# Pseudo-inverse products across the partition halves, two samples' products alternating, with products of ones at the stage's border

## The diff under test

The first product of a head now goes to the other partition half than its input (`across`), so a sample's matrices change halves with every step. ScalarE writes the scaled copy `cc` to the other half as well, in two operations per sample instead of one, and `gg` is made from `cc` and the bank. The unit of work is one sample's slot instead of a step of four: in slot j TensorE alternates the second products of slot j - 2 with the first products of slot j. The pieces of the group before are spread over the slots. `kept_running` makes products of ones on TensorE in the setup block (12 x 4) and ahead of the first slot (4 x 4). The setup also clears `cc`, and the factor `SC` moves from the last step to the ones of `zr`.

```diff
+        def kept_running(pe, times):
+
+            for _ in range(times):
+                for i in range(4):
+                    pe.matmul(tb[0][:, 128 * i:128 * i + 128], G.ones[:, :], G.ident[:, :], start=True, stop=True)
+
...
+            @block.tensor
+            def _(pe):
+                kept_running(pe, 12)
...
+        LAG = 2
+        across = [(sides[0][1], sides[1][1]), (sides[1][1], sides[0][1])]
...
-        BACK = {"heads": 0, "divide": 0, "o_turn": 1, "project": 2, "add": 2, "norm": 3, "y_turn": 4, "logits": 5, "store": 5}
+        AT = {"project": (0, 2), "heads": (1, 0), "o_turn": (2, 1), "y_turn": (2, 4), "logits": (3, 5),
+              "add": (0, 2), "divide": (1, 0), "norm": (2, 3), "store": (3, 5)}
+
+        def tails(j, use):
+            t, i = divmod(j, SL)
+            return tail(t, AT[use][1]) if AT[use][0] == i else None
+
+        SLOTS = TOTAL * SL
+        END = (TOTAL + STEPS + 3) * SL
...
+                def step_end(x):
+                    t, s = divmod(x, SL)
                     r, k = divmod(t, STEPS)
-                    if r < GROUPS:
-                        for s in range(SL):
-                            dve.wait_ge(Z["a_ps"], SL * t + s + 1)
-                            dve.scalar_tensor_tensor(gg[s][:], w[r % 2][s][:], LINEAR, tiles(b[s]), ALU.mult, ALU.add)\
-                               .then_inc(Z["g"], 1)
-                    for use, what in (("norm", norm), ("store", store), ("divide", divide), ("add", add)):
-                        n = tail(t, BACK[use])
+                    dve.wait_ge(Z["n_ps"], x + 1)
+                    if k < STEPS - 1:
...
+                def cubed(x):
+                    s = x % SL
+                    dve.wait_ge(Z["c"], x + 1)
+                    dve.wait_ge(Z["a_ps"], x + 1)
+                    dve.scalar_tensor_tensor(gg[s][:], cc[s][:], LINEAR / 3.25, tiles(b[s]), ALU.mult, ALU.add)\
+                       .then_inc(Z["g"], 1)
+
+                for j in range(END):
+                    if LAG <= j < SLOTS + LAG:
+                        step_end(j - LAG)
+                    if j < SLOTS:
+                        cubed(j)
+                    for use, what in (("add", add), ("divide", divide), ("norm", norm), ("store", store)):
+                        n = tails(j, use)
                         if n is not None:
                             what(n)
-                    if r < GROUPS:
-                        for s in range(SL):
-                            dve.wait_ge(Z["n_ps"], SL * t + s + 1)
-                            dve.wait_ge(Z["c"], SL * t + s + 1)
-                            if k < STEPS - 1:
-                                dve.scalar_tensor_tensor(w[r % 2][s][:], tiles(b[s]), QUARTIC, cc[s][:], ALU.mult, ALU.add)\
-                                   .then_inc(Z["wn"], 1)
-                            else:
-                                if r:
-                                    dve.wait_ge(Z["o_ps"], SL * (r - 1) + s + 1)
-                                for i, rows in sides:
-                                    last = dve.scalar_tensor_tensor(
-                                        zr[s][rows, :, HD * i:HD * i + HD], tiles(b[s])[rows, :, LR:LM],
-                                        QUARTIC / SC, cc[s][rows, :, LR:LM], ALU.mult, ALU.add)
-                                last.then_inc(Z["zr"], 1)
...
+                def other_side(x):
+                    t, s = divmod(x, SL)
+                    r, k = divmod(t, STEPS)
+                    if k:
+                        act.wait_ge(Z["wn"], SL * ((STEPS - 1) * r + k - 1) + s + 1)
+                    else:
+                        act.wait_ge(Z["w"], SL * r + s + 1)
+                        if r:
+                            act.wait_ge(Z["zr"], SL * (r - 1) + s + 1)
+                    for here, there in across:
+                        last = act.mul(cc[s][there, :, :], w[r % 2][s][here, :, :], 3.25)
+                    last.then_inc(Z["c"], 1)
...
-                            if k < STEPS - 1:
-                                act.mul(cc[s][:], ws[:], 3.25).then_inc(Z["c"], 1)
-                            else:
-                                act.mul(cc[s][:, :, LR:LM], ws[:, :, LR:LM], 3.25 / SC).then_inc(Z["c"], 1)
...
-                def each_head(lhs, rhs, out, a, onto):
-                    for q in range(PAIRS):
-                        for _, k in sides:
-                            last = pe.matmul(out[k, q * LM + a:(q + 1) * LM], lhs[k, q, 0:LR], rhs[k, q, a:LM],
-                                             start=(q == 0 and not onto), stop=True, skip_group_check=True)
-                    return last
+                def square(x, q, here, there):
+                    t, s = divmod(x, SL)
+                    m = w[t // STEPS % 2][s]
+                    return pe.matmul(b[s][there, q * LM:(q + 1) * LM], m[here, q, 0:LR], m[here, q, :], start=(q == 0), stop=True,
+                                     skip_group_check=True)
+
+                def fourth(x, q, here):
+                    t, s = divmod(x, SL)
+                    a = 0 if t % STEPS < STEPS - 1 else LR
+                    return pe.matmul(b[s][here, q * LM + a:(q + 1) * LM], gg[s][here, q, 0:LR], gg[s][here, q, a:LM],
+                                     start=False, stop=True, skip_group_check=True)
...
-                for t in range(END):
-                    r, k = divmod(t, STEPS)
-                    if r < GROUPS:
-                        for s in range(SL):
-                            ws = w[r % 2][s]
-                            if k:
-                                pe.wait_ge(Z["wn"], SL * ((STEPS - 1) * r + k - 1) + s + 1)
-                            else:
-                                pe.wait_ge(Z["w"], SL * r + s + 1)
-                                if r:
-                                    pe.wait_ge(Z["zr"], SL * (r - 1) + s + 1)
-                            each_head(ws, ws, b[s], 0, False).then_inc(Z["a_ps"], 1)
-                    for use, what in (("heads", heads), ("o_turn", o_turn), ("project", project), ("y_turn", y_turn),
+                kept_running(pe, 4)
+                for j in range(END):
+                    first, second = j < SLOTS, LAG <= j < SLOTS + LAG
+                    if first:
+                        t, s = divmod(j, SL)
+                        r, k = divmod(t, STEPS)
+                        if k:
+                            pe.wait_ge(Z["wn"], SL * ((STEPS - 1) * r + k - 1) + s + 1)
+                        else:
+                            pe.wait_ge(Z["w"], SL * r + s + 1)
+                            if r:
+                                pe.wait_ge(Z["zr"], SL * (r - 1) + s + 1)
+                    if second:
+                        pe.wait_ge(Z["g"], j - LAG + 1)
+                    for q in range(PAIRS):
+                        for here, there in across:
+                            if second:
+                                onto = fourth(j - LAG, q, here)
+                            if first:
+                                new = square(j, q, here, there)
+                    if second:
+                        onto.then_inc(Z["n_ps"], 1)
+                    if first:
+                        new.then_inc(Z["a_ps"], 1)
+                    for use, what in (("project", project), ("heads", heads), ("o_turn", o_turn), ("y_turn", y_turn),
                                       ("logits", logits)):
-                        n = tail(t, BACK[use])
+                        n = tails(j, use)
                         if n is not None:
                             what(n)
-                    if r < GROUPS:
-                        for s in range(SL):
-                            pe.wait_ge(Z["g"], SL * t + s + 1)
-                            each_head(gg[s], gg[s], b[s], 0 if k < STEPS - 1 else LR, True).then_inc(Z["n_ps"], 1)
```

More of the change, by code:

```diff
@@ L1607, in _ @@
                     dve.memset(b[s][:], 0.0)
+                    dve.memset(cc[s][:], 0.0)
                     dve.memset(oT1[s][D1:D1 + 1, :], 1.0)
@@ L1610, in _ @@
                     link(dve.memset(zr[s][:], 0.0))
-                    link(dve.tensor_copy(zr[s][:, :, 2 * HD:ZW],
-                                         dmask[:, 0:2 * HD:HD].unsqueeze(1).broadcast_to([128, PAIRS, 2])))
+                    link(dve.tensor_scalar(zr[s][:, :, 2 * HD:ZW],
+                                           dmask[:, 0:2 * HD:HD].unsqueeze(1).broadcast_to([128, PAIRS, 2]), SC, None,
+                                           ALU.mult))
                 dve.wait_ge(S["red"], 1)
@@ L1622, in _ @@
                     .then_inc(S["red"], 1)
+            @block.tensor
+            def _(pe):
+                kept_running(pe, 12)
         clear(nc, [S["red"], Z["setup"], Z["dve_chain"]])
         TOTAL = GROUPS * STEPS
+        LAG = 2
+        assert SL == 2 * LAG
+        across = [(sides[0][1], sides[1][1]), (sides[1][1], sides[0][1])]
         def tail(t, back):
```

(52 more changed lines are left out.)

## What the kernel has to compute

```python
z = jnp.swapaxes(x, -1, -2) / (jnp.max(col) * jnp.max(row))
I = jnp.eye(x.shape[-1], dtype=x.dtype)
for _ in range(iters):
    xz = x @ z
    z = 0.25 * z @ (13.0 * I - xz @ (15.0 * I - xz @ (7.0 * I - xz)))
...
out = attn1 @ (attn2_inv @ (attn3 @ v))
```

## The kernel as it stood

| What | us |
|---|---|
| median of 3 runs (lowest, highest) | 3017.8 (3007.92, 3022.14) |
| profiled execution, its own time | 3010.78 |
| its span | 3008.7 |
| TensorE busy | 2646.7 (88%) |
| VectorE busy | 2001.7 (67%) |
| ScalarE busy | 1300.7 (43%) |
| TensorE idle before the stage's first product | 14.18 |
| the stage's first burst of 96 records, from 1917.02 us on | 5.36 |

### Profiler output for the unedited kernel

The page is one execution under the profiler, slowest core; times in us unless marked ns, Lnnn a source line. Parts: engine busy times, 40 slices in busy tenths (PEclk is TensorE's granted clock), DMA queues, the critical chain, the costliest instruction groups (busy, mean ns, idle before and its releaser), DMA issues. The chain is left out here.

```text
span 3008.7 us, 107149 instructions
## 1 busy us (share of the span) xinstructions
PE 2646.7 (88%) x45628; PEld 2411.6 (80%) x45628; DVE 2001.7 (67%) x5037; ACT 1300.7 (43%) x3306; POOL 621.3 (21%) x1018
## 2 busy tenths in 40 slices
PE   6689999999997569973999999799999999944998
PEld 6677777777776459972999998799999999944997
DVE  7467777777774645542888888677777777742342
ACT  5345555555553024431666666333333333302443
POOL 1112222222221235530111110000000000023553
PEclk9889999999997579996999999799999999857999
DMA  7322333233332255631111111211111111025553
GB/s 231 103 53 71 76 71 71 71 71 71 73 74 53 71 187 173 174 106 73 65 67 67 67 67 67 90 56 37 52 52 41 48 52 41 7 69 180 171 175 105
DMA packets 174599, 259.33 MB, mean 86 GB/s; under 512 B 90877, under 2 KB 130666, under 8 KB 171781
## 3 DMA queue, kind: packets, MB, share of 16 engines
q1 hardware_dynamic: 163759, 232.38, 25.7%
q0 software_dynamic: 10368, 20.10, 3.1%
HBM read 174.56 MB, written 79.34 MB: 84 GB/s over the span
## 5 line engine op out<-in xcount | busy, mean ns | idle before, releaser
L1746 PE MATMUL banks<-l_w 48*48 48x64 f32 x9216 | 294.4, 224 | 15.7 <-ACT l_w L1710 14.2
L1746 PEld LDWEIGHTS banks<-l_w 48*48 48x48 f32 x9216 | 283.8, 127 | 16.7 <-ACT l_w L1710 14.4
L1746 PE MATMUL banks<-l_g 48*48 48x64 f32 (+1 forms) x9216 | 275.1, 216 | 0.0
L1746 PEld LDWEIGHTS banks<-l_g 48*48 48x48 f32 x9216 | 261.8, 123 | 7.6 <-issue 4.1
L1094 ACT ACTIVATE f_hT<-banks,f_w1s 128x128 f32<-128x128 f32 x648 | 179.4, 376 | 202.4 <-PE banks L1120 202.4
L1683 DVE SCALAR_TENSOR_TENSOR l_g<-l_w,banks 128x384 f32<-128x384 f32 x384 | 211.6, 553 | 60.6 <-PE banks L1746 25.2
L1726 ACT ACTIVATE l_c<-l_w 128x384 f32<-128x384 f32 x320 | 163.8, 523 | 180.1 <-DVE l_w L1694 133.7
L1130 PE MATMUL banks<-f_w2s,f_hT 128*128 x1296 | 239.0, 335 | 0.0
L1130 PEld LDWEIGHTS banks<-f_w2s,f_hT 128*128 128x128 f32 x1296 | 207.7, 190 | 12.8
L1694 DVE SCALAR_TENSOR_TENSOR l_w<-banks,l_c 128x384 f32<-128x384 f32 x320 | 173.0, 556 | 30.0 <-PE banks L1746 8.9
L504 DVE TENSOR_REDUCE l_nm<-banks 93x12 f32<-93x1116 f32 x64 | 84.3, 1317 | 161.9 <-PE banks L656 161.9
(11 more groups left out here) (356 smaller groups left out, 6674.3 us busy)
## 6 DMA issues: line engine op xcount, KB each, us to landing
f_w1s<-f_w SPq DMA_DIRECT2D x108, 579.0 KB, 4.1
mixed<-l_am SPq DMA_DIRECT2D x256, 104.6 KB
l_aT<-mixed SPq DMA_DIRECT2D x64, 418.5 KB
landmark_p<-l_p1T SPq DMA_DIRECT2D x64, 279.0 KB, 2.8
l_pT<-landmark_p SPq DMA_DIRECT2D x64, 279.0 KB, 2.8
landmark_w<-l_w SPq DMA_DIRECT2D x64, 195.0 KB, 3.1
l_wr<-landmark_w SPq DMA_DIRECT2D x64, 195.0 KB, 3.9
f_w2s<-f_w SPq DMA_DIRECT2D x16, 576.0 KB, 7.5
```

The source lines that it names most:

```text
L1746: last = pe.matmul(out[k, q * LM + a:(q + 1) * LM], lhs[k, q, 0:LR], rhs[k, q, a:LM], start=(q == 0 and not onto), stop=True, skip_group_c ...
```

## Expected

It took TensorE to bound the kernel in the pseudo-inverse stage and summed 3018 - 20 (pace) - 12 (step alone) + 4 (setup, ones, lag) + 3 (waits) = 2993 us, range 2930 to 3060.

## Timing with the edit

Change in run time: +5.2%.

The changed kernel takes 3174.86 us (median of 3 runs, 3169.98 to 3174.89) against 3017.8 before: a ratio of 1.0522, with a 95% interval of 1.0489 to 1.0556. It is 157 us slower, where 2993 us had been forecast.

A forecast was written before the change was run, and what follows sets the result against it.

The forecast's parts named there:

- a step that ran alone: Pseudo-inverse stage, burst behind the 16-column ones: 4.49 us instead of 2.85; up to 26 us return if overlapped, 12 counted.
- The pace of the products: Pseudo-inverse stage, 64-column records: reaching the 16-column pace would give 95 us; a fifth to a quarter taken, 20 us.
- The 23 ns taken as a floor: Pseudo-inverse stage: 23 ns per record, from the 16-column burst, taken as the best pace more overlap can reach.
- The rival named: Consecutive products sharing a row half may not stream two blocks at once: 3 ns more per record, 51 us; slower 0.28.
- the slower side: Whole kernel slower than before: chance 0.28, with about 3065 us for the strongest way there.
- Setup, products of ones at the border and lag: Products of ones, longer setup and two slots of lag: a cost of net 4 us.
- Tighter waits: VectorE's two operations per sample, 553 + 556 ns, have one slot of 1.36 us to hide in: 3 us for waits.
- The doubled copies on ScalarE: ScalarE's doubled copies: claimed to cost nothing, since ScalarE has room.

## Review

### Why the prediction was wrong

**The main cause.** With the change TensorE's granted clock is 0.50 (1.2 GHz) for 827 of the 851 us of the pseudo-inverse stage, where it was 0.50 for 64 of 698 us before. A sample's share of the stage went from 1.82 to 2.21 us. Its 48 product records got faster, from 1.39 to 1.24 us on the average, as four blocks of the array now work at once instead of two. Everything else that TensorE does there went from 0.43 to 0.98 us. The same work in the new order, but with two blocks and the clock at full throughout, took 0.54 us, so most of that loss is the clock. That the low clock makes the loss was shown from three sides. With the changed kernel plus one product of ones in each slot the traced stage was at full clock (2.4 GHz) throughout and the kernel took 2959.86 us instead of 3174.86, though it does more work. With the crossing of the halves alone undone, so that two blocks work instead of four and all else of the change is kept, the clock was at full for the whole stage and the kernel took 3045.16 us. And one kernel, the one with a product of ones per slot, took 2945 to 2963 us in the executions whose clock held and 3355 to 3395 in those that lost it.

**The step that failed first: the clock was taken for granted.** The prediction's sum has no term for TensorE's clock. It saw that the burst behind the 16-column ones took 4.49 us instead of 2.85, put this down to a step that ran alone, and counted 12 us as returned. In the trace before, the granted clock is 0.50 from 2394.0 to 2397.4 us, in the middle of just that burst, and 1.00 on either side. So the signs of a clock that can fall were read as a cost of the order of work. Nor did the prediction ask what TensorE would have to do in a slot once its products went faster. At full clock the new kernel's TensorE was busy for only 1.8 to 2.4 of 3 us in the first group, as it waited for VectorE and ScalarE between bursts (ScalarE was busy for up to 2.9 of 3 us). The clock fell 17 us into the stage, came back once for 7 us, and was then at half for the last 816 us of the stage, with TensorE shown busy for all of the 700 us from 2000 to 2700. The Trainium skill, in TensorE: Matmul & The Clock Gate (Part 1), has the gate in two states, 1.2 and 2.4 GHz, set by how busy the engine has been. The trace agrees on the two levels. It does not bear out that an engine which the profile shows as busy is at the upper one: here it stayed at the lower one, and the measurement decides.

**The pace of the products was mis-sized.** The prediction argued that the two records of a float32 product must follow each other on one block, so that two records at a time would be the most, and credited 20 us. The trace shows waves. A wave holds one record of each product in it. With two blocks it has two records; with four blocks it has four, at the same distance of waves (mostly 56 ns at full clock with two blocks and with four). A record went from 53.1 to 26.2 ns at half clock. At full clock it went from 27.6 to 15.5 ns in the short time that the changed kernel was there, and to 14.5 ns where products of ones kept the clock at full. The 23 ns taken as a floor from the bursts with 16 columns was no floor for four blocks: those bursts too had used only two. On this point the Trainium skill, TensorEngine Tiling (Array Packing), Key Properties, says that different tiles can load and multiply in parallel, and the trace agrees, four records starting within 20 ns.

**The rival named was the wrong one.** For the slower side the prediction feared that two blocks in one row half could not stream together, at 3 ns per record more and 3065 us in all. They can: the same pace gain refutes it. The slower side came out, the mechanism did not, and the loss, 157 us, was more than three times the 47 feared.

**The small terms.** Setup, products of ones at the border and lag were put at 4 us net. The setup alone grew by 7.0 us (10.1 to 17.1): VectorE has more to clear there, and both the 48 products of ones in it and those ahead of the first slot outlast what VectorE and ScalarE do meanwhile. Tighter waits were put at 3 us. With the crossing undone, the slots cost 19 us of stage, and some 51 at the same clock (an estimate that takes the 64 us at half clock before as worth 32). The doubled copies on ScalarE were put at nothing, since it has room. At full clock in the first group it had little, with up to 2.9 of 3 us busy.

**What stays open.** What it is about four blocks that loses the clock is not shown. That TensorE is left with too little to do is argued from the changed kernel's two falls: TensorE was busy for only 60 to 70 per cent of the 7 us ahead of each. In the kernel before, however, nine of the ten falls inside the stage came with TensorE shown busy for all of the 7 us ahead of them, so waits that the profile shows cannot be the whole of it. With a product of ones in every slot, too, an execution lost the clock at 1971 us, though TensorE was busy for 29.3 of the 30 us from 1930 to 1960. How far shorter streaming and the waits between slots each weigh was not parted either: with the two kinds of products apart, at 23.4 ns per record, the clock was at half for 561 of 901 us, between the kernel with two blocks (none of 717 us) and that with four (827 of 851). Nor was it tried whether the products of ones help by the time they fill or by using the whole array. Why some executions of one and the same program hold the clock and others lose it was not found.

### What to carry to other kernels

When a change makes TensorE's work shorter, work out what TensorE will then do per round at full clock; if other engines feed it more slowly than it now works, the gain may turn into waiting and come with half the clock for all that TensorE does. Which of the two brings the other was not parted here. Read the granted clock of the stage before the busy shares: 100 us busy of 100 meant 0.50 in one kernel and 1.00 in another. Work that keeps the clock up can pay although it is useless (here about 54 us under the kernel before in the four executions that held it), but it has to be timed over many executions: three of the seven lost the clock and took some 340 to 380 us more than the kernel before.

### What the runs showed of the hardware that was not expected

- Float32 products of 48 x 48 weights and 64 columns run on four blocks of the array at once at almost no loss: waves of four records, mostly 56 ns apart at full clock, against waves of two, 56 ns apart as well (14.5 and 27.7 ns per record on the average).
- TensorE starts products of a later burst ahead of the last ones of the current burst when they work on other blocks. With the second products of a slot placed ahead of all its first ones, two to six records of the second products started behind the first of the first ones at 380 of 382 changeovers, and the mean pace at full clock was 23.4 ns where two blocks alone gave 27.7.
- A full-array product of ones between bursts on small blocks costs more than a second one right behind it: a slot without pieces took 1.24 us with one, of which 0.7 were its 48 records, and 1.46 with two. With one, 0.54 us of the slot lay beside the 48 records; the second added only 0.22.
- The half clock lasted 816 us on end in the changed kernel's stage, from 1963 us to its end, with TensorE shown busy for 100 of every 100 us from 2000 to 2700 us.
